# A distance filter kernel: Square and Gaussian instructions over two pairs, and the second filter as two 64-row matmuls added in PSUM

## The edit

Squares and Gaussians of all but the first two pairs are made for two pairs in one instruction of 2048 columns. They take turns: the Gaussians stand in even pairs, the squares in odd ones, between Ln and Exp; ahead of Ln there is no instruction of its own now. The ring of distance tiles has 8 places and `gauss` 4, and four more distance loads are issued at the start. The second filter of a chunk becomes two matmuls on 64 rows each, the first with `start`, the second added in PSUM; the order of the twelve matmuls of a pair alternates between the lower and the upper rows, and the second half waits for the first by a semaphore.

```diff
-        dist_wide = sb("dist_wide", [P, RING, 2, HALF])
+        dist_wide = sb("dist_wide", [P, D_RING, 2, HALF])
-        gauss = sb("gauss", [P, 2, 2, HALF])
+        gauss = sb("gauss", [P, 4, 2, HALF])
...
+            def squares_of_two(b, p):
+
+                d = p % D_RING
+                act.wait_ge(gauss_done, by_two(b, p) - 1)
+                act.wait_ge(dist_in[d], loads_of(b, p, 2, D_RING))
+                act.wait_ge(dist_in[d + 1], loads_of(b, p + 1, 2, D_RING))
+                nc.scalar.activation(sq[:, :, :, :], dist_wide[:, d:d + 2, :, :], ACT.Square,
+                                     bias=offs_col[:, 0:1]).then_inc(sq_done, 1)
+
+            def gaussians_of_two(b, p):
+                act.wait_ge(sq_done, by_two(b, p))
+                nc.scalar.activation(gauss[:, p % 4:p % 4 + 2, :, :], sq[:, :, :, :], ACT.Exp,
+                                     scale=COEFF).then_inc(gauss_done, 1)
...
-                    if more:
-                        square(b + over, (p + 2) % PAIRS, g + 1)
                     ln_z(g, p % 2, safe_z)
-                    ahead = p + 6
-                    if not last or ahead < PAIRS:
-                        act.wait_ge(sq_done, g + 3)
-                        load_dist(b + ahead // PAIRS, ahead % PAIRS)
-                    if more:
-                        gaussians(b + over, (p + 2) % PAIRS)
+                    if follows(p + 10):
+
+                        act.wait_ge(sq_done, by_two(b, p + 2))
+                        load_dist(b + (p + 10) // PAIRS, (p + 10) % PAIRS)
+                    if p % 2 == 0 and follows(p + 2):
+                        gaussians_of_two(b + (p + 2) // PAIRS, (p + 2) % PAIRS)
+                    if p % 2 == 1 and follows(p + 3):
+                        squares_of_two(b + (p + 3) // PAIRS, (p + 3) % PAIRS)
                     if p == STEP_EXP:
                         exp_hidden(slots_before(b) + 1)
                     if p == STEP_LN:
                         ln_hidden(b + 1)
-                    if not last or p + 1 < PAIRS:
+                    if follows(p + 1):
                         exp_z(g + 1, safe_z, g + 1)
...
+            for p in range(RING + 2, D_RING + 2):
+                load_dist(p // PAIRS, p % PAIRS)
+            squares_of_two(0, 2)
...
+            def filter2(buf, c, part, first):
+
+                rows = slice(part * M, (part + 1) * M)
+                return nc.tensor.matmul(filt_ps[:, c, :], w2_sb[rows, :], h[rows, buf, c, :],
+                                        start=first, stop=not first)
...
                 pe.wait_ge(h_done, g + 1)
                 pe.wait_ge(filt_taken, TAKEN_CREDIT - 3 + CHUNKS * g)
-                filter2(buf, 0).then_inc(filt_ready, 1)
+                filter2(buf, 0, low, True).then_inc(half_a, 1)
                 pe.wait_ge(filt_taken, TAKEN_CREDIT - 2 + CHUNKS * g)
-                filter2(buf, 1).then_inc(filt_ready, 1)
+                filter2(buf, 1, high, True).then_inc(half_b, 1)
                 pe.wait_ge(filt_taken, TAKEN_CREDIT - 1 + CHUNKS * g)
-                filter2(buf, 2).then_inc(filt_ready, 1)
+                filter2(buf, 2, low, True).then_inc(half_a, 1)
+
+                pe.wait_ge(half_a, 3 * g + 1)
+                filter2(buf, 0, high, False).then_inc(filt_b, 1)
+                pe.wait_ge(half_b, g + 1)
+                filter2(buf, 1, low, False).then_inc(filt_a, 1)
+                pe.wait_ge(half_a, 3 * g + 2)
+                filter2(buf, 2, high, False).then_inc(filt_b, 1)
+
                 if more:
 
                     pe.wait_ge(z_taken, g + 2)
                     slot(b, odd, p, last)
-                    pe.wait_ge(gauss_done, g + 3)
-                    filter1(buf, 0)
-                    filter1(buf, 1)
-                    filter1(buf, 2).then_inc(z_ready, 1)
+                    pe.wait_ge(gauss_done, by_two(b, ahead))
+                    filter1(ahead, 0)
+                    filter1(ahead, 1)
+                pe.wait_ge(filt_taken, TAKEN_CREDIT + CHUNKS * g)
+                filter2(buf, 3, low, True).then_inc(half_a, 1)
+                if more:
...
-                    filter1(buf, 3).then_inc(z_ready, 1)
-                pe.wait_ge(filt_taken, TAKEN_CREDIT + CHUNKS * g)
-                filter2(buf, 3).then_inc(filt_ready, 1)
+                    filter1(ahead, 3).then_inc(z_ready, 1)
+                    filter1(ahead, 2).then_inc(z_ready, 1)
+                pe.wait_ge(half_a, 3 * g + 3)
+                filter2(buf, 3, high, False).then_inc(filt_b, 1)
```

More of the change, by code:

```diff
@@ L16 @@
 RING = 4
+D_RING = 8
 R_RING = 4
@@ L130, in gnn_kernel @@
         squares_stored = sem("squares_stored")
-        dist_in = [sem(f"dist_in_{k}") for k in range(RING)]
+        dist_in = [sem(f"dist_in_{k}") for k in range(D_RING)]
         sq_in = [sem(f"sq_in_{k}") for k in range(RING)]
@@ L140, in gnn_kernel @@
         h_done = sem("h_done")
-        filt_ready = sem("filt_ready")
+        half_a = sem("half_a")
+        half_b = sem("half_b")
+        filt_a = sem("filt_a")
+        filt_b = sem("filt_b")
         filt_taken = sem("filt_taken")
@@ L157, in gnn_kernel @@
         out_written = sem("out_written")
-        FILT_CREDIT, TAKEN_CREDIT, SUM_CREDIT, X_CREDIT, OUT_CREDIT = 8, 16, 4, 1, 32
+        A_CREDIT, B_CREDIT, TAKEN_CREDIT, SUM_CREDIT, X_CREDIT, OUT_CREDIT = 2, 6, 16, 4, 1, 32
         FIRST_SLOTS = 3
@@ L171, in slots_before, with loads_of, by_two @@
             return FIRST_SLOTS + SLOTS * b
-        def loads_of(b, p, copies):
-            return 16 * copies * ((PAIRS // RING) * b + p // RING + 1)
+        def loads_of(b, p, copies, ring):
+            return 16 * copies * ((PAIRS // ring) * b + p // ring + 1)
+        def by_two(b, p):
+            return (PAIRS // 2) * b + p // 2 + 2
         block = ctx.enter_context(nc.Block())
@@ L189, in load_dist @@
                 for u in range(2):
-                    sp.dma_start(dist_wide[u * M:(u + 1) * M, p % RING, :, :],
-                                 distances[b, p // 2, u, t:t + 2, :].partition_broadcast(M)).then_inc(dist_in[p % RING], 16)
+                    sp.dma_start(dist_wide[u * M:(u + 1) * M, p, :, :],
+                                 distances[b, p // 2, u, t:t + 2, :].partition_broadcast(M)).then_inc(dist_in[p], 16)
             def store_squares(b):
@@ L282, in factors @@
                 p = n // 2
-                pool.wait_ge(sq_in[p % RING], loads_of(b, p, 1))
+                pool.wait_ge(sq_in[p % RING], loads_of(b, p, 1, RING))
                 pool.wait_ge(filt_taken, TAKEN_CREDIT - 2 * (R_RING - 1) + 2 * t)
@@ L377, in chunk @@
                 n = 2 * p + c // 2
-                dve.wait_ge(filt_ready, FILT_CREDIT + CHUNKS * g + c + 1)
+                if c == 1:
+                    dve.wait_ge(filt_a, A_CREDIT + g + 1)
+                else:
+                    dve.wait_ge(filt_b, B_CREDIT + 3 * g + (c + 3) // 2)
                 dve.wait_ge(factor_done, b * TILES + n + 1)
@@ L492, in load_dist, with first_square, first_gaussians @@
                 for u in range(2):
[L493 to L500, removed]
-                                     bias=offs_col[:, 0:1]).then_inc(sq_done, 1)
-            def gaussians(b, p):
-                act.wait_ge(sq_done, PAIRS * b + p + 1)
-                nc.scalar.activation(gauss[:, p % 2, :, :], sq[:, p % 2, :, :], ACT.Exp, scale=COEFF).then_inc(gauss_done, 1)
+                    act.dma_start(dist_wide[u * M:(u + 1) * M, p % D_RING, :, :],
+                                  distances[b, p // 2, u, t:t + 2, :].partition_broadcast(M)).then_inc(dist_in[p % D_RING], 16)
+            def first_square(p):
+                act.wait_ge(dist_in[p], loads_of(0, p, 2, D_RING))
+                nc.scalar.activation(sq[:, p, :, :], dist_wide[:, p, :, :], ACT.Square,
+                                     bias=offs_col[:, 0:1]).then_inc(sq_done, 1)
+            def first_gaussians(p):
+                act.wait_ge(sq_done, p + 1)
+                nc.scalar.activation(gauss[:, p, :, :], sq[:, p, :, :], ACT.Exp, scale=COEFF).then_inc(gauss_done, 1)
+            def squares_of_two(b, p):
[9 more added lines that the diff above has]
+                                     scale=COEFF).then_inc(gauss_done, 1)
             def exp_z(g, safe_z, read):
@@ L514, in ln_z @@
             def ln_z(g, buf, safe_z):
-                act.wait_ge(filt_ready, FILT_CREDIT - CHUNKS + CHUNKS * g)
+                act.wait_ge(filt_a, A_CREDIT - 1 + g)
+                act.wait_ge(filt_b, B_CREDIT - 3 + 3 * g)
                 if safe_z:
@@ L531, in ln_hidden, with batch, follows @@
                 nc.scalar.activation(hd[:, :], soft_d[:, :], ACT.Ln, bias=0.5, scale=0.5).then_inc(hd_done, 1)
-            def batch(b, last, safe_z):
+            def batch(b, left, safe_z):
                 for p in range(PAIRS):
                     g = b * PAIRS + p
-                    more = not last or p + 2 < PAIRS
-                    over = (p + 2) // PAIRS
```

(56 more changed lines are left out.)

## The program it belongs to

```python
diff = e[:, :, :, None] - offsets                  # 64 offsets
g = jnp.exp(coeff * diff * diff)
h = ssp(jnp.einsum('bijg,fg->bijf', g, W1) + b1)
Wf = jnp.einsum('bijf,gf->bijg', h, W2) + b2
rf = jnp.einsum('bjd,fd->bjf', r, Wa)              # r = relu(layernorm(x))
y = jnp.einsum('bjf,bijf->bif', rf, Wf * Am * Am)  # Am = e, the distances
y = ssp(jnp.einsum('bif,df->bid', y, Wd1) + bd1)
y = jnp.einsum('bid,ed->bie', y, Wd2) + bd2
out = x + y
```

## The kernel as it stood

| what | value |
|---|---|
| time, median of 3 runs | 2967.05 us |
| the profiled execution | 2963.63 us |
| its span, first to last instruction | 2961.8 us |
| mean granted TensorE clock | 0.995 |
| TensorE matmul busy | 2922.9 us (99%) |
| ScalarE busy | 2916.7 us (98%) |
| VectorE busy | 2705.4 us (91%) |
| GpSimd busy | 2533.4 us (86%) |
| DMA, mean | 278 GB/s |
| first filter's eight matmul instructions of one pair, from 1505.67 us | 1.99 us |
| longest wait of VectorE, at the start, for the load of `adj_sb` | 26.2 us |

### Profiler output for the unedited kernel

How to read it: one execution, slowest core, us unless ns; L and a number is a source line. 1 busy time by engine, 2 the same in 40 slices (tenths; PEclk the granted TensorE clock), 3 DMA queues, 4 the chain that set the end, 5 groups by cost and what they waited for, 6 DMA issues and landing times.

```text
span 2961.8 us, 47381 instructions
## 1 busy us (share of the span) xinstructions
PE 2922.9 (99%) x8777; PEld 1186.1 (40%) x8777; DVE 2705.4 (91%) x4624; ACT 2916.7 (98%) x2179; POOL 2533.4 (86%) x1348
## 2 busy tenths in 40 slices
PE   6999999999999999999999999999999999999998
PEld 2444444444444444444444444444444444444443
DVE  4999999999999999999999999999999999999998
ACT  6999999999999999999999999999999999999997
POOL 4888888888888888888898888888888888888886
PEclk8999999999999999999999999999999999999999
DMA  8999999999999999999999999999999999999995
GB/s 233 274 276 277 290 294 293 281 281 269 292 272 288 281 277 298 281 268 285 284 292 283 282 283 285 282 278 285 280 281 282 284 289 281 277 287 278 283 279 153
DMA packets 192676, 822.95 MB, mean 278 GB/s; under 512 B 28689, under 2 KB 61457, under 8 KB 127121
## 3 DMA queue, kind: packets, MB, share of 16 engines
q1 hardware_dynamic: 111376, 556.35, 61.6%
q10 hardware_dynamic: 81280, 266.40, 35.7%
HBM read 814.25 MB, written 8.39 MB: 278 GB/s over the span
## 4 chain that ended last, share of the span: by engine, by line
PE 98%; DMA 1%; DVE 0%; SPq 0%; issue 0%; DVEq 0%; ACT 0%; POOL 0%
PE filt_ps L587 62%; PE z_ps L583 33%; DMA adj_sb<-distances 1%; PE z_ps L602 1%; PE z_ps L594 1%; PE z_ps L598 1%; PE z_ps L603 0%; PE z_ps L591 0%; DVE product L380 0%; SPq L200 0%; DMA squares<-adj_sq 0%; DVE yt L388 0%; SPq L203 0%; SPq L190 0%; SPq L182 0%
## 5 line engine op out<-in xcount | busy, mean ns | idle before, releaser
L285 POOL TENSOR_TENSOR factor<-sq_wide,rft 128x1024 f32<-128x1024 f32 x1024 | 2414.2, 2362 | 393.1 <-DVE product L380 269.3
L587 PE MATMUL filt_ps<-h,weights_sb 128*128 128x512 f32 x4096 | 1898.4, 606 | 16.9 <-DVE product L380 16.2
L380 DVE SCALAR_TENSOR_TENSOR product<-filt_ps,b_col,factor 128x512 f32<-128x512 f32 x2048 | 1518.9, 744 | 141.1 <-PE filt_ps L587 135.1
L388 DVE TENSOR_REDUCE yt<-product 128x4 f32<-128x512 f32 x2048 | 1386.3, 680 | 0.5 <-DVE product L380 0.5
L587 PEld LDWEIGHTS filt_ps<-h,weights_sb 128*128 128x128 f32 x4096 | 736.9, 190 | 1143.4 <-issue 971.0
L511 ACT ACTIVATE soft<-z_ps,weights_sb 128x2048 f32<-128x2048 f32 x512 | 1044.3, 2040 | 20.4 <-PE z_ps L583 20.2
L583 PE MATMUL z_ps<-gauss,weights_sb 64*128 64x512 f32 x4096 | 1026.9, 618 | 1.9 <-ACT soft L511 1.9
L519 ACT ACTIVATE h<-soft 128x2048 f32<-128x2048 f32 x512 | 1019.0, 1990 | 0.2
L500 ACT ACTIVATE sq<-dist_wide,weights_sb 128x1024 f32<-128x1024 f32 x512 | 629.3, 1229 | 8.7 <-DMA weights_sb<-weights 7.5
L583 PEld LDWEIGHTS z_ps<-gauss,weights_sb 64*128 64x128 f32 x4096 | 369.2, 186 | 540.1 <-issue 511.5
L505 ACT ACTIVATE gauss<-sq 128x1024 f32<-128x1024 f32 x512 | 580.4, 1134 | 0.1
(11 more groups left out here) (42 smaller groups left out, 279.0 us busy)
## 6 DMA issues: line engine op xcount, KB each, us to landing
sq_wide<-squares SPq DMA_DIRECT2D x512, 1024.0 KB, 13.2
dist_wide<-distances ACTq DMA_DIRECT2D x1016, 256.0 KB, 8.5
squares<-adj_sq SPq DMA_DIRECT2D x512, 8.0 KB
x_sb<-x_t SPq DMA_DIRECT2D x64, 64.0 KB, 7.8
adj_sb<-distances SPq DMA_DIRECT2D x64, 64.0 KB, 13.9
out_t<-out_sb SPq DMA_DIRECT2D x64, 64.0 KB, 13.5
dist_wide<-distances SPq DMA_DIRECT2D x8, 256.0 KB, 5.7
weights_sb<-weights SPq DMA_DIRECT2D x1, 545.5 KB, 6.2
```

The costliest lines, as they stand in the source:

```text
L285: nc.gpsimd.tensor_tensor(factor[:, n % R_RING, :, :].rearrange("p u (c j) -> p u c j", c=GROUPS), sq_wide[:, p % RING, :, n % 2, :].rearr ...
L380: nc.vector.scalar_tensor_tensor(out=product[:, c, :], in0=filt_ps[:, c, :], scalar=b2_col[:, 0:1], in1=factor[:, n % R_RING, c % 2, :], o ...
L388: nc.vector.tensor_reduce(yt[:, odd, first:first + (GROUPS - 1) * ROWS + 1:ROWS], product[:, c, :].rearrange("p (r j) -> p r j", r=GROUPS) ...
L587: return nc.tensor.matmul(filt_ps[:, c, :], w2_sb[:, :], h[:, buf, c, :], start=True, stop=True)
```

## Timing with the edit

The kernel now needs 1.6% more time.

The changed kernel takes 3013.65 us (median of 4 runs, 3012.82 to 3019.01) against 2965.74 us of the kernel before on the same chip: 1.0161 times as long, with a 95% interval of 1.0144 to 1.0179. It is 48 us slower; the span of the profiled execution grew from 2961.8 to 3011.6 us.

What follows compares the result with a forecast made beforehand. The prediction took ScalarE to set the pace, at 5.64 us a pair. It summed 2967 us before, 43 for the loop's 512 pairs and 5 for the start to 3015 us, with a range of 2985 to 3065.

Steps and rivals of the forecast that it cites:

- The step that Ln behind its Exp costs more than the wide instructions save: ScalarE's loop: the new order and wide instructions together make a pair 5.725 us, 0.085 more than before, +43 us over 512 pairs.
- What the wide instructions save: ScalarE's Squares and Gaussians: 2048-column instructions save fixed cost, 0.29 us for two pairs, 0.145 for one.
- TensorE's halves as free: Second filter on TensorE: the halves cost no more than the whole, on an engine that waits for ScalarE.
- The price of 0.23 us for Exp and Ln side by side: ScalarE, every pair: Ln starts 2.08 us after the Exp it reads instead of 1.85, so 0.23 us is lost.
- That TensorE gets faster: TensorE loses the switches between 128-row and 64-row tiles, which shortens an engine that waits for ScalarE.
- The two durations that the prediction named, 3.70 and 1.99 us: TensorE's two filters take about these times and run beside ScalarE, whose pair takes 5.64 us.
- The start: Four more 0.5 MB distance loads compete with loads VectorE waits for: about 7 us at 278 GB/s, counted as 5.
- The way to the faster side: ScalarE's loop: if Ln behind Exp costs nothing extra, a pair takes 5.495 us, about 2898 us in all; faster 0.09.

## Review

### Why the time came out as predicted, and which step was wrong

The prediction said 3015 us, slower than before; 3013.65 us was measured, inside the range of 2985 to 3065. Part of this was luck: most of the loss hangs on the split of the second filter into halves, which the prediction counted as free. Its parts:

**The main cause: Ln directly behind its Exp.** The kernel is 48 us slower because ScalarE, the full engine, now runs Ln directly behind the Exp whose result it reads. In the old order Exp cost 1.850 us to the next start, in the new one 2.040, and Ln costs 0.013 more: 0.204 us, or 104 us over 512 pairs, and the wide instructions give back only 72. The step that Ln behind its Exp costs more than the wide instructions save came true for this kernel. But 0.06 of the 0.204 us, 31 us in all, came by way of TensorE's halves; without them order and width cancel. With ScalarE's order alone changed in the old kernel (Exp and Ln side by side, narrow instructions, whole matmuls) it took 3060 instead of 2967 us.

**What the wide instructions save.** Step: 0.145 us for a pair. Nearly right: Square and Gaussian cost 1.987 us for a pair before and 1.847 wide, where no wait on TensorE comes in, 0.140 us or 72 us over the run. The Trainium skill's page "ScalarE: Activation LUTs", section "What ACT_TABLE_LOAD costs", puts a fixed cost of 186 ns on an activation, about 93 ns more with a per-partition bias, 0.833 ns for each column and an overlap of about 93 ns between neighbours. The trace agrees, with 0.95 and 1.80 us from start to start for Gaussians of 1024 and 2048 columns, and 1.04 and 1.89 for Squares, which have such a bias.

**The failed step: TensorE's halves as free.** Step: the second filter as two halves shortens an engine that waits for ScalarE, so it is off the path. Wrong. With whole matmuls put back and all of ScalarE's change kept, the kernel took 2976.66 us: of the 48 us of loss, 37 hang on the halves. ScalarE's new program without them runs at 5.645 us a pair against 5.640 before, so wide instructions and the new order alone cancel, and what is left is mostly a longer start. The halves cost in two ways.

- A wait instruction between Exp and Ln. Two half results in different orders are counted by two semaphores here, so Ln has three waits instead of two. With two, Ln itself carried the wait on its Exp in 496 of 512 pairs and started 1.98 us after it; with three, the wait on the Exp is an instruction of its own ahead of all 512 Lns, and they start 2.04 us after it. With one of the two waits on halves left out and the halves kept, 496 pairs went back to 1.98 and the time to 2991.9 us, 22 us less. This cost is not the halves' alone: with Exp and Ln side by side in the old kernel, with whole matmuls, 449 of the 512 pairs had the wait instruction too, and in exactly as many the gap was 2.03 us or more.
- A later first filter. The second filter's last chunk now stands among the first filter's matmuls. With the halves alone in the old kernel the first filter's results took 2.85 us instead of 1.99, Exp came 0.49 us late in about one pair of a batch, and the time rose to 3000 us. In the changed kernel the same pairs lose 0.09 us (1.89 instead of 1.80 from Gaussian to Exp), about 5 us in all, and 0.14 with one filter wait of Ln left out, which fits a lateness that shows less, the slower ScalarE itself is.

**Why the sum was still right.** The price of 0.23 us for Exp and Ln side by side was read where it happens in the old kernel, in its last pairs, 2.08 us from Exp to Ln. In the old kernel, too, the wait on the Exp is an instruction of its own, as its queue row shows (512 times):

```profile
L518 ACTq EVENT_SEMAPHORE  x512: 17/17/17, 18.5 to 2944.2; - x171
```

So the price most likely held the 0.06 us that the halves bring to the new kernel, without naming it. The sum gave 0.085 us more for a pair; 0.0755 was measured, from 0.204 for 0.23, 0.140 for 0.145, and 0.012 for Exp's wait on TensorE, which was not in the sum. That is 39 us instead of 43, and the start (about 8 us instead of 5) and about 4 us in the last batches, which the sum left out, made up for it. The same sum for ScalarE's part without the halves would also have given 3015 us, 38 too high.

**That TensorE gets faster was right, and gave nothing.** In the old kernel TensorE took 5.55 us for a pair from first filter to first filter, under ScalarE's 5.64:

```profile
1500.12 1.99 PE L583 MATMUL z_ps<-gauss,weights_sb 64*128 64x512 f32 x8
1502.04 3.70 PE L587 MATMUL filt_ps<-h,weights_sb 128*128 128x512 f32 x8
1505.67 1.99 PE L583 MATMUL z_ps<-gauss,weights_sb 64*128 64x512 f32 x8
```

The two durations that the prediction named, 3.70 and 1.99 us, overlap at their ends; added up they would have been more than a pair of ScalarE's. In halves, where TensorE had a backlog, a pair took 5.26 us. The Trainium skill's page "TensorEngine Tiling (Array Packing)", section "Key Properties", says that a change of tiling mode drains the engine. The trace agrees as far as it goes, since with 64-row tiles in both filters a pair is 0.29 us shorter; no run here separates the drain from the rest of the change. And ScalarE had no idle time for it to fill.

**The start.** Step: four more loads compete with those that VectorE waits for, counted at 5 us. The mechanism was right: VectorE's longest wait at the start, for the load of `adj_sb`, grew from 26.2 to 32.4 us:

```profile
48.59 0.29 DVE L339 BATCH_NORM_STATS2 stats<-x_sb 128x6 f32<-128x128 f32 x1 [32.37 <-DMA adj_sb<-distances]
```

The start was 7.7 us longer (the fourth Exp over `z_ps` at 59.64 instead of 51.93 us). With these loads left out and the lead of the loop back at 6 pairs, that wait was 20.9 us and the start 11.6 us shorter, but about 12.5 us of waits for distances came up in the loop, and the time did not move (3016.24 us).

**The way to the faster side did not come.** It asked that Ln behind Exp cost nothing extra. A try to get there, with a wide instruction between Exp and Ln and two buffers for Exp's result, brought Exp back to 1.85 us but gave Ln's result to TensorE later by that wide instruction, so that the next Exp waited for the first filter, and took 3078 us.

Still open: why the wait instruction costs 0.06 us when it takes 17 ns itself, and why Ln in the old kernel's last pairs started 2.06 to 2.08 us after Exp and not 2.04.

### What to carry to other kernels

On an engine that is full, count from start to start, and ask of each instruction whether it reads what the one just before it wrote: here the pair cost 0.13 us more than with another instruction between them, and 0.19 with the wait on the first as an instruction of its own ahead of the second. Wider instructions gained just as much as the order they brought lost, so a fusion has to be counted with the order that it leaves. A change on an engine that is not the bottleneck still hands over results later or by more semaphores, and here both landed on the engine that was.

### What was not expected of the hardware

A semaphore wait costs 0.06 us more on ScalarE when it is an instruction of its own than when the reader carries it, where the reader stands directly behind the instruction waited for: 2.04 against 1.98 us from Exp to Ln. With Exp and Ln side by side in the old kernel both values stand in one trace, 449 and 63 times, as many as there are Lns with and without the wait instruction; with one filter wait left out of the changed kernel, 496 of the 512 wait instructions went away and the 0.06 us with them. With a Square between Exp and Ln the same wait instruction costs nothing: the kernel before has it ahead of every Ln, and Square to Ln takes 1.039 us. Nor is the 0.13 us special to Exp and Ln: at the start of the kernel before, the first Gaussian stands directly behind the Square that it reads and starts 1.17 us after it, against 1.04 from a Square to an instruction that does not read it:

```profile
9.48 1.15 ACT L500 ACTIVATE sq<-dist_wide,weights_sb 128x1024 f32<-128x1024 f32 x1 [7.45 <-DMA weights_sb<-weights]
10.65 1.06 ACT L505 ACTIVATE gauss<-sq 128x1024 f32<-128x1024 f32 x1
```
